# The last layer's weights are rounded beside the sparse layer ahead, and its rows inside its feed-forward

**Trace summary.** One profiled execution on the slowest core, in us unless ns is written; L12 is line 12 of the kernel. 1 busy time (PEld: TensorE's weight loads), 2 busy tenths in 40 slices (PEclk: granted clock), 3 DMA queues, 4 the chain that ended last, 5 costly groups with the idle time before them and its releaser, 6 DMA issues. The chain is left out here.

```text
span 2854.0 us, 36597 instructions
## 1 busy us (share of the span) xinstructions
PE 2215.2 (78%) x12230; PEld 1308.4 (46%) x12231; DVE 1264.8 (44%) x2406; ACT 1095.0 (38%) x2197; POOL 682.6 (24%) x581
## 2 busy tenths in 40 slices
PE   4899999943948658999994599967739998481687
PEld 2333333333923422333333499953329998231354
DVE  4654444065154566778723300024540000549565
ACT  2424444421315303666672244424414443151211
POOL 0238888801410130000000122210002222104011
PEclk9999999975968875999997699988959999685699
DMA  1000000023510260242403466630156664100001
GB/s 60 4 1 12 14 10 15 20 63 104 178 50 1 68 119 5 35 56 31 60 1 124 158 196 199 201 129 18 55 169 198 201 195 139 53 1 31 10 15 35
DMA packets 145976, 216.36 MB, mean 76 GB/s; under 512 B 39856, under 2 KB 101996, under 8 KB 145852
## 3 DMA queue, kind: packets, MB, share of 16 engines
q1 hardware_dynamic: 136156, 188.27, 24.3%
q0 software_dynamic: 9696, 26.49, 2.5%
HBM read 182.00 MB, written 30.15 MB: 74 GB/s over the span
## 5 line engine op out<-in xcount | busy, mean ns | idle before, releaser
L2841 PE MATMUL experts_up_ps<-experts_rowT,experts_w 128*128 128x128 f32 x2864 | 341.1, 277 | 0.0
L1802 DVE TENSOR_REDUCE heads_part_max<-heads_shared_ps 128x2 f32<-128x1024 f32 x256 | 299.9, 1219 | 90.3 <-PE heads_shared_ps L1719 90.3
L1786 ACT ACTIVATE heads_probs<-heads_score_ps 128x512 f32<-128x512 f32 x512 | 266.4, 603 | 191.2 <-PE heads_score_ps L1741 191.2
L2841 PEld LDWEIGHTS experts_up_ps<-experts_rowT,experts_w 128*128 128x128 f32 x2864 | 333.0, 194 | 0.2
L2991 DVE TENSOR_TENSOR experts_y<-experts_down_ps,experts_b_now 128x256 f32<-128x256 f32 x78 | 33.1, 424 | 556.3 <-PE experts_down_ps L2851 556.3
L1320 POOL TENSOR_TENSOR core_xT<-core_xT,heads_probs 128x1024 f32<-128x1024 f32 (+1 forms) x112 | 264.4, 2361 | 32.4 <-ACT heads_probs L1489 22.7
L2901 ACT ACTIVATE experts_hT<-experts_up_ps,experts_b_now 128x128 f32<-128x128 f32 x624 | 222.9, 367 | 47.8 <-PE experts_up_ps L2841 10.5
L1528 DVE TENSOR_REDUCE heads_part_max<-heads_shared_ps 128x1 f32<-128x512 f32 x256 | 164.5, 685 | 153.5 <-PE heads_shared_ps L1362 153.4
L1741 PE MATMUL heads_score_ps<-heads_q,heads_k 66*128 66x512 f32 x512 | 197.8, 474 | 29.8 <-ACT heads_probs L1786 25.6
L2790 POOL DMA_INDIRECT y_dram<-experts_y,experts_index x101 | 99.4, 984 | 456.2 <-DVE experts_y L2991 411.5
L1489 ACT ACTIVATE heads_probs<-heads_score_ps 128x1024 f32<-128x1024 f32 x128 | 131.0, 1023 | 186.9 <-PE heads_score_ps L1389 177.1
(11 more groups left out here) (561 smaller groups left out, 3241.7 us busy)
## 6 DMA issues: line engine op xcount, KB each, us to landing
experts_w<-in_L_ffn_W SPq DMA_DIRECT2D x39, 1024.0 KB, 5.2
experts_w<-in_L_ffn_w SPq DMA_DIRECT2D x39, 1024.0 KB, 5.2
experts_w<-in_L_ffn_W SPq DMA_DIRECT2D x23, 512.0 KB, 4.0
core_xT<-y_dram SPq DMA_DIRECT2D x20, 512.0 KB, 4.8
experts_b_now<-in_L_ffn_b SPq DMA_DIRECT2D x78, 128.0 KB, 2.9
heads_q<-l_queries SPq DMA_DIRECT2D x32, 256.0 KB, 11.8
heads_k<-l_keys SPq DMA_DIRECT2D x32, 256.0 KB, 14.2
l1f_w<-in_L_ffn_W SPq DMA_DIRECT2D x8, 1024.0 KB, 11.8
```

The lines of the kernel that those rows point to most:

```text
L1786: act.activation(probs[:, t % SLOTS_OF_PROBS, r, :], score_ps[:, i % RING, :], ACT.Exp, scale=SC).then_inc(exp_done, 1)
L1802: dve.tensor_reduce(part_max[:, g % 2, 2 * pair:2 * pair + 2, s, x], two, AX.X, ALU.max).then_inc(shared_read, 1)
L2841: done = pe.matmul(up_ps[:, f % 4, 0:SLOT], w1_sb[:, u, c, f * P:(f + 1) * P], rowT[:, u % 2, c, :], start=(c == 0), stop=(c == DC - 1))
```

**Timings so far.**

| what | us |
|---|---|
| time, median of 3 runs | 2851.25 (2847.18 to 2856.83) |
| profiled execution: its own time | 2855.69 |
| profiled execution: span | 2854.0 |
| TensorE busy (matmul) | 2215.2 (78%) |
| VectorE busy | 1264.8 (44%) |
| ScalarE busy | 1095.0 (38%) |
| GpSimd busy | 682.6 (24%) |

**Reference program.**

```python
def fp4_quant_dequant(x):
    xb = x.reshape(shape[:-1] + (shape[-1] // 16, 16))
    scale = jnp.max(jnp.abs(xb), axis=-1, keepdims=True) / 6.0
    scale = jnp.maximum(scale, jnp.float32(1e-12))
    xn = xb / scale
    idx = jnp.searchsorted(_MID, jnp.abs(xn))
    q = _GRID[idx] * jnp.sign(xn) * scale
    return q.reshape(shape)
...
# L3_ffn: w_gate, w_up [704, 256], w_down [256, 704]
gate = fp4_linear(x, w_gate)      # both operands go through fp4_quant_dequant
y = fp4_linear(x, w_up)
h = jax.nn.silu(gate) * y
return fp4_linear(h, w_down)
...
x = x + _L2_ffn_ref(_layernorm(x, axis=-1), ...)      # top 2 of 8 experts, 256 -> 1024 -> 256
x = x + _L3_xattn_ref(_layernorm(x, axis=-1), ctx_1024, ...)
x = x + _L3_ffn_ref(_layernorm(x, axis=-1), ...)
```

**Change tried.** The stage fp4_weights is gone. The weights are loaded after the loads of the first four slots of L2's sparse layer; from slot 6 on VectorE rounds one piece of them after each slot's result (12 pieces 256 wide, then two 704 wide), in its own unrolled list of slots. After the last slot TensorE turns them and ScalarE copies them, while the layer's rows come back, which now land in the buffer of the first weights and not in xT. The last normalisation no longer turns its rows. In the feed-forward VectorE rounds the rows two tiles at a time ahead of each even tile, TensorE turns each tile between gate/up and down, and ScalarE places it, where a DMA from xT did before; the loops of this stage are unrolled.

```diff
-def fp4_weights(nc, core, name, rows_in, w_gate, w_up, w_down, gateT, upT, downT, I):
...
+class Fp4Weights:
+    FIRST_SLOT = 6
...
+    def round(self, dve, slot):
+        n = slot - self.FIRST_SLOT
+        if not 0 <= n < len(self.pieces):
+            return
+        if n == 0:
+            dve.wait_ge(self.loaded, 80)
...
+        after(dve.tensor_reduce(peak, fp4_blocks(src), AX.X, ALU.max, apply_absolute_value=True))
+        after(dve.tensor_scalar(scale, peak, 1.0 / 6.0, 1e-12, ALU.mult, ALU.max))
+        after(dve.reciprocal(inverse, scale))
+        after(dve.tensor_scalar(inverse, inverse, 1.0 - 2.0 ** -23, None, ALU.mult))
+        after(fp4_divide(dve, after, src, inverse, x, power))
+        after(fp4_snap(dve, after, x, power))
+        fp4_multiply(dve, src, x, scale).then_inc(self.rounded, 1)
+        dve.wait_ge(self.rounded, n + 1)
...
 def fp4_ffn
-                sp.dma_start(xqT[:, u, :, :], core.xT[:, :, bass.ds(t * P, P)]).then_inc(x_placed[u], 16)
...
+            def body(t, u):
+                if t % TILES == ROWS_AT and t // TILES + 1 < NT // TILES:
+                    round_rows(t // TILES + 1)
                 base = t * TILE_STEPS
                 dve.wait_ge(silu_done, t + 1)
...
+            def turn(t):
+                pe.wait_ge(x_rounded, t // TILES + 1)
+                at_least(pe, x_placed, t)
+                for c in range(DC):
+                    done = pe.transpose(x_ps[:, c * P:(c + 1) * P], rows_in[:, t, c * P:(c + 1) * P], core.ident[:])
+                done.then_inc(x_turned, 1)
...
                 done.then_inc(gate_done, 1)
-                if not (isinstance(t, int) and t == 0):
+                if t + 1 < NT:
+                    turn(t + 1)
+                if t:
                     finish(t - 1, 1 - u)
...
+            def place(t):
+                act.wait_ge(x_turned, t + 1)
+                at_least(act, gate_done, t - 1)
+                act.activation(xqT[:, t % 2, :, :], x_ps[:, 0:D].rearrange("p (c n) -> p c n", c=DC),
+                               ACT.Copy).then_inc(x_placed, 1)
...
 def sparse_experts
-        back = core.xT[:].rearrange("p c t -> p (c t)")[:, 0:2 * K * TILES * D].rearrange(
+        back = w1_sb[:].rearrange("p u c f -> p (u c f)")[:, 0:2 * K * TILES * D].rearrange(
...
+            if beside is not None:
+                pe.wait_ge(act_done, SLOTS * FC)
+                beside.turn(pe, core, up_ps[:, 0:2, :])
...
-            slots(dve, body)
+                for s in range(SLOTS):
+                    body(s, s % WB, s // WB)
+                    beside.round(dve, s)
```

More of the change, by code:

```diff
@@ L170, in layer_norm @@
 def layer_norm(nc, core, name, rows_out=None, second_eps=None, gain=None, shift=None,
-               source=None):
+               source=None, turned_too=True):
     GROUPS = 2
@@ L286, in _ @@
         def _(pe):
-            for t in range(NT):
+            for t in range(NT if turned_too else 0):
                 pe.wait_ge(hat_done, t + 1)
@@ L312, in _ @@
                 act.wait_ge(loaded, 32)
+            if not turned_too:
+                roots(1)
+                return
             for i in range(NT // 2):
@@ new lines, with __init__, begin @@
+class Fp4Weights:
+    FIRST_SLOT = 6
+    def __init__(self, keep, w_gate, w_up, w_down):
+        self.I = I = w_gate.shape[0]
+        self.IC = IC = -(-I // P)
+        self.weights = (w_gate, w_up, w_down)
+        self.gateT, self.upT = keep.sb("gateT", [P, DC, I]), keep.sb("upT", [P, DC, I])
+        self.downT = keep.sb("downT", [P, IC, D])
+    def begin(self, st, rows, spare):
+        I, IC = self.I, self.IC
+        rows, spare = (x.rearrange("p a b -> p (a b)") for x in (rows, spare))
+        self.raw = [rows[:, k * IC * D:(k + 1) * IC * D].rearrange("p (c d) -> p c d", d=D) for k in range(2)]
+        self.raw_down = spare[:, 0:DC * I].rearrange("p (c i) -> p c i", i=I)
+        self.x, self.power = (spare[:, (DC + n) * I:(DC + n + 1) * I] for n in range(2))
+        first = (DC + 2) * I
+        n = I // FP4
+        self.peak, self.scale, self.inverse = (spare[:, first + m * n:first + (m + 1) * n] for m in range(3))
+        self.loaded, self.step, self.rounded = st.sem("fp4_loaded"), st.sem("fp4_step"), st.sem("fp4_rounded")
+        self.turned, self.copied = st.sem("fp4_turned"), st.sem("fp4_copied")
+        self.steps = 0
+        self.pieces = []
+        for k in range(2):
@@ L2378, in fp4_weights @@
             for c in range(IC):
                 rows = min(P, I - c * P)
-                pieces.append((raw[k][0:rows, c, :], rows, 0, DC, target[:, :, c * P:c * P + rows]))
+                self.pieces.append((self.raw[k][0:rows, c, :], rows, D))
+        for c in range(DC):
+            self.pieces.append((self.raw_down[:, c, :], P, I))
+        self.turns = []
+        for k, target in enumerate((self.gateT, self.upT)):
+            for c in range(IC):
+                rows = min(P, I - c * P)
+                self.turns.append((k * IC + c, 0, DC, target[:, :, c * P:c * P + rows]))
@@ L2381, in fp4_weights @@
         for c in range(DC):
             for j in range(0, IC, 4):
[L2383 to L2451, removed]
@@ L2454, in fp4_ffn, with load @@
-def fp4_ffn(nc, core, name, gateT, upT, downT, I):
+                self.turns.append((2 * IC + c, j, min(4, IC - j), self.downT[:, j:min(IC, j + 4), c * P:(c + 1) * P]))
+    def load(self, sp):
+        full = self.I // P * P
+        for k, w in enumerate(self.weights[0:2]):
+            sp.dma_start(self.raw[k][:, 0:self.I // P, :],
+                         w[0:full, :].rearrange("(c p) d -> p c d", p=P)).then_inc(self.loaded, 16)
+            sp.dma_start(self.raw[k][0:self.I - full, self.IC - 1, :], w[full:self.I, :]).then_inc(self.loaded, 16)
+        sp.dma_start(self.raw_down[:], chunked(self.weights[2])).then_inc(self.loaded, 16)
@@ new lines, in round, with after @@
+    def round(self, dve, slot):
+        n = slot - self.FIRST_SLOT
+        if not 0 <= n < len(self.pieces):
+            return
+        if n == 0:
+            dve.wait_ge(self.loaded, 80)
+        def after(ins):
+            ins.then_inc(self.step, 1)
+            self.steps += 1
+            dve.wait_ge(self.step, self.steps)
+        src, rows, width = self.pieces[n]
+        blocks = width // FP4
+        x, power = self.x[0:rows, 0:width], self.power[0:rows, 0:width]
+        peak, scale, inverse = (of[0:rows, 0:blocks] for of in (self.peak, self.scale, self.inverse))
+        after(dve.tensor_reduce(peak, fp4_blocks(src), AX.X, ALU.max, apply_absolute_value=True))
[6 more added lines that the diff above has]
+        dve.wait_ge(self.rounded, n + 1)
@@ new lines, in turn @@
+    def turn(self, pe, core, banks):
+        for i, (piece, j0, blocks, _) in enumerate(self.turns):
+            src, rows, width = self.pieces[piece]
+            pe.wait_ge(self.rounded, piece + 1)
+            if i >= 2:
+                pe.wait_ge(self.copied, i - 1)
+            for j in range(blocks):
+                x0 = (j0 + j) * P
+                cols = min(P, width - x0)
+                done = pe.transpose(banks[0:cols, i % 2, j * P:j * P + rows], src[:, x0:x0 + cols],
+                                    core.ident[0:rows, 0:rows])
+            done.then_inc(self.turned, 1)
@@ new lines, in keep @@
+    def keep(self, act, banks):
+        for i, (piece, j0, blocks, dst) in enumerate(self.turns):
+            _, rows, width = self.pieces[piece]
+            bank = banks[:, i % 2, :].rearrange("p (j n) -> p j n", n=P)
+            act.wait_ge(self.turned, i + 1)
+            tail = (j0 + blocks) * P - width
+            if tail <= 0:
+                act.activation(dst, bank[:, 0:blocks, 0:rows], ACT.Copy).then_inc(self.copied, 1)
+                continue
+            if blocks > 1:
+                act.activation(dst[:, 0:blocks - 1, :], bank[:, 0:blocks - 1, 0:rows], ACT.Copy)
+            act.activation(dst[0:P - tail, blocks - 1, :], bank[0:P - tail, blocks - 1, 0:rows],
+                           ACT.Copy).then_inc(self.copied, 1)
+        act.wait_ge(self.copied, len(self.turns))
@@ L2456, in fp4_ffn @@
+def fp4_ffn(nc, core, name, rows_in, gateT, upT, downT, I):
     IC = -(-I // P)
     HI = I // 2
+    TILES = 2
+    ROWS_AT = 0
     with Stage(nc, name) as st:
@@ L2463, in fp4_ffn @@
         scratch = [Fp4Scratch(st, f"scratch{u}", I) for u in range(2)]
+        of_rows = Fp4Scratch(st, "rows", TILES * D)
         snapped = st.sem("snapped")
@@ L2468, in fp4_ffn @@
         down_ps = st.ps("down_ps", [P, 512])
-        step, x_placed = st.sem("step"), [st.sem("x_placed_even"), st.sem("x_placed_odd")]
+        x_ps = st.ps("x_ps", [P, 512])
+        step, row_step, x_rounded = st.sem("step"), st.sem("row_step"), st.sem("x_rounded")
+        x_turned, x_placed = st.sem("x_turned"), st.sem("x_placed")
         gate_done, silu_done, h_done = st.sem("gate_done"), st.sem("silu_done"), st.sem("h_done")
@@ L2473, in fp4_ffn, with tiles @@
```

(97 more changed lines are left out.)

**After the run.** The edit saved 2.7% of the run time.

The kernel with the change took 2776.14 us (median of 4 runs, 2773.64 to 2783.25) against 2854.03 us for the kernel before on the same chip: a ratio of 0.9732, with a 95% interval of 0.9713 to 0.975, or about 78 us less. (The 2851.25 us given ahead are the median of three of the runs of before.) The profiled execution of after has a span of 2773.8 us; before it was 2854.0.

A forecast was written before the change was run, and what follows sets the result against it. The path that sets the end held the rounding stage between last normalisation and feed-forward, 92.1 us with nothing else running. 2851 - 87 + 12 (feed-forward) + 1 (weights' turning) gave about 2777 us, range 2766 to 2789.

The forecast's parts named there:

- The stage is worth about 87 us: Between last normalisation and feed-forward: 92 us of stage and 1 us of turning go, 6.5 us come; 87 us less.
- The weights' rounding fits into VectorE's idle time between the slots' results: Sparse layer: VectorE idles 6.82 us per slot; twelve 3.5 us pieces fit, two of 6.5 to 7 us just fill it.
- The feed-forward pays about 12 us: Feed-forward: the rows' rounding lump and turning make two tiles take 20.8 us in place of 19.3, 12 us more.
- The strongest way to the other side: Sparse layer and feed-forward: GpSimd slows VectorE's roundings, about 130 us together, giving 2906 us; slower had chance 0.02.

**Why the prediction was right.**

Forecast: 2777 us; measured: 2776.14 us. The main cause is that a stage of 92.1 us, a chain of 77.3 us on VectorE and 14.8 us of turning and first loads behind it, with nothing else to do in the kernel, left the path that sets the end: the stretch from the last normalisation to the first gate product fell from 106.4 to 19.6 us, by 86.8 us, while the feed-forward grew by 10.1 us and the sparse layer, which took in the weights' rounding, by nothing.

That the two times meet within 1 us is partly luck. The forecast was 74 us less than 2851 us (87 less, 12 and 1 more), and 78 us less than 2854 us was measured; by the stretches that the change touches it was 77 us less (86.8 and 0.5 less, 10.1 more).

- *The stage is worth about 87 us.* Right, 86.8. The rounding of two tiles of rows that stands in its place took 5.4 us, estimated at 5.5. With only the weights moved 63.3 us of this stretch were left and the kernel took 2812.81 us, with only the rows moved 72.8 and 2833.55; neither half is the whole.
- *The weights' rounding fits into VectorE's idle time between the slots' results.* Right. The narrow pieces left 3.1 of 6.82 us idle, and each of the two wide ones filled a slot of 7.25 us to the brim. The slots took 271.59 us in place of 271.53.
- *The feed-forward pays about 12 us, for the turning on TensorE and for the wait behind the lump of rounding.* The mechanism was right, and the size, 10.1, near in part by luck. From the third tile on the gaps account for 8.0 us: the turning cost 0.2 us in each of 13 tiles (9.90 in place of 9.64 to 9.72; 0.4 was expected), and the hidden row that the lump on VectorE makes late cost 1.72 us three times (11.62 in place of 9.90), once in four tiles and not something in every pair. The other 2.1 us were in no term of the forecast: 0.9 in the first two tiles and 1.2 at the very end, where the last twelve down products took 5.79 us in place of 4.58, at a granted clock of 0.50 in place of 0.66. With the rows' rounding left out but for the first two tiles, all steady gaps were 9.90 us and the feed-forward 5.9 us shorter; 5.2 of them are the three stalls, and 0.7 the last down products (5.06 us there).
- *The strongest way to the other side, GpSimd's work slowing VectorE's rounding everywhere, which would have cost 130 us.* It was real in the old stage, where the weights took 61.4 us beside GpSimd's row work and 40.8 us without it. In the sparse layer it hardly shows. GpSimd's scatter and gather, 0.98 us each, both fall on a narrow piece of VectorE's work, but only one small step in it took longer, 0.38 us where its like took 0.17; in a wide piece one took 0.42 in place of 0.18. In the feed-forward, where GpSimd multiplies beside it, the piece for two tiles of rows took at most 5.7 us, and 5.4 us ahead of the loop.

On that last point the Trainium skill's page "SBUF — State Buffer", section "SBUF: two separate sides", says that VectorE and GpSimd share one pair of ports as an exclusive lock: VectorE takes it in its two-port modes, and for an operation with two inputs from that memory when GpSimd reads there too. The traces agree in direction: beside GpSimd a 128x1280 tensor_tensor took 3.27 us and a tensor_scalar 2.85 us, where they took 1.49 and 0.83 us alone.

**What to carry to other kernels.**

A stage whose chain sits on one engine is worth nearly its whole length if that engine idles long enough elsewhere: compare the length of each piece with the idle time in one period of the host loop. With the host's result double-buffered, even the two pieces that filled the period cost nothing here. Work put into a loop that is already nearly full on TensorE costs two things that must be counted apart, its own time on TensorE and the delay of what TensorE waits for; a lump before every second tile stalled only every fourth here. Moving two halves of a stage can be worth more than the sum of each moved alone, here 86.8 us against 76.7: in the old stage the rows' work hid the weights' 10.3 us of loads, and 6.4 us of the rows' work on GpSimd lay hidden beside the weights' on VectorE, and what is hidden so is paid when the halves are moved one at a time.

**What the runs showed of the hardware.**

Taking work off TensorE made the loop slower. In the feed-forward TensorE waits once in four tiles for a hidden row that VectorE and GpSimd finish late. Without the turning of the rows from the third tile on, the feed-forward took 188.5 us in place of 180.4 (one profiled execution of each). TensorE then had less to do ahead of the late hidden row, 4.55 us busy of 6.60 in place of 5.24 of 6.70, and waited 2.13 us for it in place of 1.54. Behind that wait the granted clock was 0.55 to 0.58, near the 1.2 GHz level, in all three late tiles, and the tile was 3.1 us longer; with the turning it stayed at 1.00 (the 2.4 GHz level) in all three. The length of the wait does not decide it alone: with only the rows moved, where the same loop runs, two of three waits of 1.52 us left the clock at 1.00, and behind the third it was 0.74 and the twelve down products took 4.74 us in place of 3.05. The same is seen at the first hidden row: after 2.13 us in the kernel before the down products took 4.65 us, and after 1.92 us in the changed one 4.74, at a granted clock of 0.74 over the rest of the tile in both. What tips the clock in one late tile and not in another is not shown. The Trainium skill's page "TensorE: Matmul & The Clock Gate", section "What's actually happening", says that the throttled clock is the default and that activity releases it. The traces agree: the slow products come behind waits, and the clock is back at 1.00 in the next tile, at once or, behind one late tile, after 4.5 us more of gate products.

GpSimd and VectorE side by side kept little of what their overlap should bring. In the old stage the weights' rounding on VectorE took 61.4 us beside GpSimd's row work and 40.8 us alone, and GpSimd's four parts 32.9 us beside it (2599.71 to 2632.60) and 27.0 us alone. One after the other the two would take 67.8 us, so doing them together saved 6.4 of 27.0 us.
